# A two-layer recurrence: two more chunks projected in plain fp32, two roundings moved to VectorE, and the work put in a new order

## What was changed

NATIVE goes from 2 to 4, so chunks 2 and 3 are projected by plain fp32 matmuls, in 8 pieces rather than 24, and lose their split_x1 and x1_rest. VectorE instead of ScalarE rounds the first weight and the x of n = 4. The transposes of the second weight stand between the first and the second products of the first gate, those of the third weight stand ahead of gates(1, 1) rather than after transpose_x(4). ScalarE's split of the third weight and of Wx stands ahead of split_x(3). The DMA additions on GpSimd's queue, the pieces of the projections and the operations of VectorE are put in another order; by_suffix(0), for one, follows some 20 operations later, and by_suffix(4), decay(2, 0) and the prefixes and decays of later chunks are moved by a few places. The core of the diff:

```diff
-NATIVE = 2
+NATIVE = 4
...
+        ROUNDED = (4,)
...
+        def x_rounded(engine, n):
+
+            if n in ROUNDED:
+                engine.wait_ge(x_hi_by_dve, ROUNDED.index(n) + 1)
+            else:
+                engine.wait_ge(x_hi_ready, n + 1 - sum(m < n for m in ROUNDED))
+
+        def weight_rounded(engine, g):
+
+            if g:
+                engine.wait_ge(wt_hi_ready, g)
+            else:
+                engine.wait_ge(wt_first_ready, 1)
...
         SPLIT_AFTER = [{},
-                       {3: ((2, 0),), 4: ((2, 1),)},
-                       {1: ((3, 0),), 2: ((3, 1),)},
-                       {0: ((4, 0),), 1: ((4, 1),), 7: ((5, 0),)},
-                       {0: ((5, 1),), 7: ((6, 0), (6, 1))},
-                       {7: ((7, 0),)},
-                       {0: ((7, 1),)},
+                       {},
+                       {},
+                       {0: ((4, 0),), 1: ((4, 1),), 7: ((5, 0), (5, 1))},
+                       {6: ((6, 0), (6, 1))},
+                       {7: ((7, 0), (7, 1))},
+                       {},
                        {}]
...
-        PIECES = [{27: 3, 31: 5},
-                  {23: 4, 25: 1, 27: 6, 28: 4, 30: 3, 31: 6},
-                  {15: 4, 19: 2, 22: 3, 23: 2, 24: 3, 27: 3, 28: 2, 31: 5},
-                  {11: 2, 15: 4, 18: 1, 19: 3, 21: 1, 23: 4, 25: 1, 27: 2, 28: 1, 31: 5},
-                  {7: 3, 11: 2, 15: 4, 19: 2, 23: 3, 27: 2, 31: 8},
-                  {7: 5, 11: 2, 12: 1, 15: 4, 19: 2, 23: 4, 27: 2, 31: 4},
-                  {7: 4, 11: 2, 15: 4, 19: 2, 23: 4, 26: 1, 27: 3, 31: 4},
+        PIECES = [{27: 1, 30: 1, 31: 6},
+                  {15: 1, 19: 1, 23: 2, 26: 1, 29: 1, 31: 2},
+                  {7: 1, 11: 1, 15: 1, 19: 1, 23: 1, 27: 1, 31: 2},
+                  {11: 2, 15: 5, 16: 1, 19: 3, 23: 4, 27: 2, 31: 7},
+                  {3: 1, 7: 3, 11: 2, 15: 4, 19: 2, 23: 4, 27: 3, 29: 1, 31: 4},
+                  {3: 2, 7: 3, 11: 1, 15: 3, 19: 2, 23: 4, 27: 2, 31: 7},
+                  {3: 2, 7: 4, 11: 2, 15: 4, 19: 2, 23: 4, 27: 2, 31: 4},
                   {}]
...
             split_x(0)
-            split_w(0)
             split_w(1)
             split_x(1)
             sigmoids(0)
             inverses((0,))
             split_x(2)
             sigmoids(1)
+            split_w(2)
+            layer1_weight()
             split_x(3)
             sigmoids(2)
-            split_x(4)
             inverses((1, 2,))
             sigmoids(3)
-            split_w(2)
-            layer1_weight()
             first_state()
...
+            def round_x(n):
+
+                dve.wait_ge(xt_in_psum, n + 1)
+                nc.vector.tensor_copy(x_hi[:, chunk_of(n)], ps[:, XT:XT + 2]).then_inc(x_hi_by_dve, 1)
...
+            def round_first_weight():
+                dve.wait_ge(wt_in_psum, 1)
+                nc.vector.tensor_copy(wt_hi[:, 0], ps[:, WT[0]].rearrange("p (a h) -> p a h", a=HALVES))\
+                    .then_inc(wt_first_ready, 1)
...
+            round_first_weight()
             weight_split(0)
             chunk_split(0)
             weight_split(1)
...
             suffix(0, 3)
+            i_by_den(0)
             suffix(0, 2)
+            weight_split(2)
+            layer1_weight_rest()
+            chunk_split(3)
             suffix(0, 1)
+            suffix(0, 0)
             denominator(1)
-            chunk_split(3)
-            suffix(0, 0)
-            i_by_den(0)
-            by_suffix(0)
             denominator(2)
+            round_x(4)
             chunk_split(4)
-            i_by_den(1)
             ratio(1)
             ratio(2)
...
+                    if g == 0 and parts == "lo hi":
+                        transpose_w(1)
...
             transpose_x(0)
             transpose_w(0)
-            transpose_w(1)
             gates(0, 0)
             transpose_x(1)
             gates(0, 1)
             gates(1, 0)
             transpose_x(2)
+            transpose_w(2)
             gates(1, 1)
             transpose_x(3)
             gates(2, 0)
             gates(2, 1)
             transpose_x(4)
-            transpose_w(2)
+            gates(3, 0)
+            gates(3, 1)
             transpose_cond()
-            gates(3, 0)
             transpose_x(5)
-            gates(3, 1)
```

More of the change, by code:

```diff
@@ L77, in build @@
         wt_in_psum = sem("wt_in_psum")
+        wt_first_ready = sem("wt_first_ready")
         wt_hi_ready = sem("wt_hi_ready")
@@ L82, in build @@
         x_hi_ready = sem("x_hi_ready")
+        x_hi_by_dve = sem("x_hi_by_dve")
         x_lo_ready = sem("x_lo_ready")
@@ L186, in build @@
                      {},
-                     {3: ((6, 0),), 5: ((6, 1),)}]
+                     {2: ((6, 0),), 5: ((6, 1),)}]
         STEP_ORDER = (((0, 0), (1, 0), (0, 1), (1, 1)), ((0, 0), (0, 1), (1, 0), (1, 1)))
@@ L195, in build @@
                       {},
-                      {7: 2, 15: 2, 19: 1, 23: 3}]
-        PIECES = [{27: 3, 31: 5},
[6 rows of a table removed]
+                      {7: 3, 11: 1, 19: 1, 23: 3}]
+        PIECES = [{27: 1, 30: 1, 31: 6},
[6 rows of a table added]
                   {}]
@@ L279, in _ @@
             whole_x(1)
-            whole_x(3)
[L281 to L286, removed]
+            whole_x(2)
+            whole_x(4)
+            whole_x(6)
+            whole_x(7)
+            out_sum(0, 0)
+            whole_x(5)
+            whole_x(3)
             out_sum(1, 0)
@@ L291, in _ @@
             out_sum(2, 1)
+            out_sum(3, 0)
             out_sum(3, 1)
-            out_sum(3, 0)
             out_sum(4, 0)
@@ L444, in _ @@
         def _(dve):
+            def round_x(n):
+                dve.wait_ge(xt_in_psum, n + 1)
+                nc.vector.tensor_copy(x_hi[:, chunk_of(n)], ps[:, XT:XT + 2]).then_inc(x_hi_by_dve, 1)
             def chunk_split(n):
-                dve.wait_ge(x_hi_ready, n + 1)
+                x_rounded(dve, n)
                 c = chunk_of(n)
@@ L449, in chunk_split @@
                     .then_inc(x_lo_ready, 1)
+            def round_first_weight():
+                dve.wait_ge(wt_in_psum, 1)
+                nc.vector.tensor_copy(wt_hi[:, 0], ps[:, WT[0]].rearrange("p (a h) -> p a h", a=HALVES))\
+                    .then_inc(wt_first_ready, 1)
             def weight_split(g):
-                dve.wait_ge(wt_hi_ready, g + 1)
+                weight_rounded(dve, g)
                 nc.vector.tensor_tensor(wt_lo[:, g], ps[:, WT[g]].rearrange("p (a h) -> p a h", a=HALVES),
@@ L652, in layer1_weight_rest @@
             def layer1_weight_rest():
-                dve.wait_ge(wt_hi_ready, 4)
+                dve.wait_ge(wt_hi_ready, 3)
                 nc.vector.tensor_tensor(wx_lo[:, :, :], wx_f[:, :, :], wx_hi[:, :, :].bitcast(F32), ALU.subtract)\
@@ L690, in _ @@
             suffix(1, 3)
-            i_by_den(2)
             suffix(1, 2)
-            weight_split(2)
             suffix(1, 1)
+            suffix(1, 0)
+            i_by_den(1)
+            suffix(2, 7)
             chunk_split(5)
-            suffix(1, 0)
-            suffix(2, 7)
+            by_suffix(0)
             suffix(2, 6)
+            denominator(3)
+            denominator(4)
             suffix(2, 5)
-            denominator(3)
             suffix(2, 4)
             suffix(2, 3)
-            denominator(4)
-            by_suffix(1)
-            chunk_split(6)
+            i_by_den(2)
             suffix(2, 2)
             suffix(2, 1)
+            chunk_split(6)
+            suffix(2, 0)
             ratio(3)
-            suffix(2, 0)
+            i_by_den(3)
             suffix(3, 7)
             suffix(3, 6)
+            i_by_den(4)
             suffix(3, 5)
@@ L714, in _ @@
             suffix(3, 3)
-            layer1_weight_rest()
             suffix(3, 2)
+            chunk_split(7)
             suffix(3, 1)
@@ L722, in _ @@
             suffix(4, 5)
+            denominator(5)
+            denominator(6)
             suffix(4, 4)
@@ L726, in _ @@
             suffix(4, 1)
-            chunk_split(7)
+            by_suffix(1)
             suffix(4, 0)
[L729 to L732, removed]
             ratio(5)
@@ L739, in _ @@
             suffix(5, 2)
-            i_by_den(5)
             suffix(5, 1)
@@ L743, in _ @@
             suffix(5, 0)
+            i_by_den(5)
             suffix(6, 7)
@@ L756, in _ @@
             suffix(7, 6)
-            by_suffix(6)
             suffix(7, 5)
             suffix(7, 4)
+            by_suffix(6)
+            suffix(7, 3)
             i_by_den(7)
-            suffix(7, 3)
             suffix(7, 2)
@@ L773, in _ @@
             decay(0, 4)
+            prefix(0, 3)
             plus_decay(0, 0)
-            prefix(0, 3)
             decay(0, 5)
             first_layer(0, 0)
+            by_suffix_first(1)
             decay(0, 6)
-            by_suffix_first(1)
+            product_first(1)
             decay(0, 7)
-            product_first(1)
+            prefix(0, 4)
             decay(1, 0)
```

(139 more changed lines are left out.)

## The computation

```python
forget_gate = sigmoid(x @ W_f.T + b_f);  input_gate = sigmoid(x @ W_i.T + b_i)
gate_sum = forget_gate + input_gate + 1e-8
candidate = x @ W_h.T + b_h
log_cumprod = cumsum(log(forget_gate / gate_sum + 1e-8), axis=1)
hidden = cumsum(exp(log_cumprod[:, -1:] - padded[:, :-1]) * (input_gate / gate_sum) * candidate, axis=1)
x = x + hidden + exp(log_cumprod) * cond[:, None, :]
# second layer, 64 steps one after the other
h[t] = tanh(x[:, t] @ Wx + b + h[t-1] @ Wh)
out = x + h
```

## Where the time went without the edit

| what | value |
|---|---|
| time, median of 3 runs | 181.6 us |
| profiled execution | 182.52 us, span 180.7 us |
| TensorE matmul busy | 168.6 us (93%) |
| TensorE weight loads busy | 150.7 us (83%) |
| VectorE busy | 138.9 us (77%) |
| ScalarE busy | 114.3 us (63%) |
| mean granted clock of TensorE | 0.996 |
| chain that ended last | PE 68%, ACT 12%, DVE 11%, DMA 3% |

### Its profile

How to read it: one execution, slowest core, us unless ns; L and a number is a source line. 1 busy time by engine, 2 the same in 40 slices (tenths; PEclk the granted TensorE clock), 3 DMA queues, 4 the chain that set the end, 5 groups by cost and what they waited for, 6 DMA issues and landing times.

```text
span 180.7 us, 3033 instructions
## 1 busy us (share of the span) xinstructions
PE 168.6 (93%) x1107; PEld 150.7 (83%) x1107; DVE 138.9 (77%) x297; ACT 114.3 (63%) x232; POOL 24.6 (14%) x28
## 2 busy tenths in 40 slices
PE   6599999979999999998999999999999999999980
PEld 6488788858888888886998889898999999999970
DVE  0055399499999999999999999999999999720050
ACT  6229996999999898946333263645555564744550
POOL 1000000000000002133420041222014222222000
PEclk9999999999999999999999999999999999999998
DMA  4998350440000000949997007457359968949436
GB/s 110 219 252 192 88 140 10 117 112 0 4 2 0 0 0 0 189 91 189 198 203 126 1 6 113 58 73 123 59 97 136 161 87 128 143 59 153 72 68 170
DMA packets 34991, 17.84 MB, mean 99 GB/s; under 512 B 27232, under 2 KB 32800, under 8 KB 34976
## 3 DMA queue, kind: packets, MB, share of 16 engines
q0 software_dynamic: 4960, 7.87, 26.6%
q1 hardware_dynamic: 28928, 9.77, 26.1%
q10 hardware_dynamic: 1088, 0.00, 0.4%
HBM read 5.57 MB, written 4.19 MB: 54 GB/s over the span
## 4 chain that ended last, share of the span: by engine, by line
PE 68%; ACT 12%; DVE 11%; DMA 3%; issue 3%; SPq 1%; DVEq 0%
PE ps L1118 34%; PE ps L969 17%; PE ps L1089 10%; PE ps L1097 4%; DMA h_t<-in_L_cond_W_i 3%; ACT den L335 3%; PE ps L957 3%; DVE suf L501 2%; ACT den L338 2%; ACT L332 2%; DVE q_s L472 2%; DVE h_t L501 1%; ACT q_s L327 1%; ACT x_hi L312 1%; ACT h_t L363 1%
## 5 line engine op out<-in xcount | busy, mean ns | idle before, releaser
L1118 PE MATMUL ps<-h_t,wh_f 128*128 128x128 f32 x504 | 70.4, 279 | 1.3 <-ACT h_t L363 1.1
L1118 PEld LDWEIGHTS ps<-h_t,wh_f 128*128 128x128 f32 x504 | 62.7, 191 | 4.8 <-ACT h_t L363 3.7
L363 ACT ACTIVATE h_t<-ps,bias 128x64 f32<-128x64 f32 x112 | 32.8, 314 | 40.5 <-PE ps L1118 36.9
L969 PE MATMUL ps<-x_hi,wt_lo 128*128 128x512 f32 x96 | 37.1, 396 | 1.2 <-ACT r_d L327 1.2
L969 PE MATMUL ps<-x_hi,wt_hi 128*128 128x512 f32 x96 | 36.6, 391 | 0.0
L969 PE MATMUL ps<-x_lo,wt_hi 128*128 128x512 f32 x96 | 31.9, 390 | 0.0
L275 POOL DMA_DIRECT2D den<-h_t x14 | 16.8, 1266 | 62.6 <-ACT h_t L363 62.6
L969 PEld LDWEIGHTS ps<-x_hi,wt_lo 128*128 128x128 f32 x96 | 18.0, 188 | 5.2 <-issue 1.6
L969 PEld LDWEIGHTS ps<-x_lo,wt_hi 128*128 128x128 f32 x96 | 18.0, 188 | 3.9
L969 PEld LDWEIGHTS ps<-x_hi,wt_hi 128*128 128x128 f32 x96 | 17.9, 188 | 3.5
L569 DVE SCALAR_TENSOR_TENSOR r_d<-r_d 128x128 f32<-128x128 f32 x64 | 18.1, 283 | 0.1
(11 more groups left out here) (71 smaller groups left out, 220.2 us busy)
## 6 DMA issues: line engine op xcount, KB each, us to landing
x_rows<-in_x SPq DMA_DIRECT2D x16, 256.0 KB, 4.3
x_lo<-x_hi POOLq DMA_DIRECT2D x8, 512.0 KB, 6.0
den<-h_t POOLq DMA_DIRECT2D x14, 256.0 KB, 4.5
out_x<-x_rows SPq DMA_DIRECT2D x50, 64.0 KB, 2.3
out_x<-x_rows SPq DMA_DIRECT2D x2, 256.0 KB, 4.0
out_x<-x_rows SPq DMA_DIRECT2D x2, 192.0 KB, 2.8
h_t<-in_L_cond_W_f SPq DMA_DIRECT2D x1, 256.0 KB, 5.4
h_t<-in_L_cond_W_i SPq DMA_DIRECT2D x1, 256.0 KB, 6.3
```

What stands on the lines that cost most here:

```text
L363: nc.scalar.activation(h, z, ACT.Tanh, bias=bias[:, 3, a:a + 1]).then_inc(h_ready, 1)
L969: last = nc.tensor.matmul(to, w[:, dk, rows], v[:, c, dk], start=opens and dk == 0 and k == 0, stop=closes and dk == 1 and k == len(pairs) ...
L1118: return nc.tensor.matmul(bank[:, :, cols(t // 2)], wh_f[:, dk, a * P:(a + 1) * P], twice, start=False, stop=dk == 1, skip_group_check=True)
```

## Timing with the edit

New time over old: 0.9893, so faster.

The changed kernel takes 180.09 us (median of 4 runs, 179.63 to 180.19) against 181.68 us (181.5 to 181.79): 1.59 us less. The ratio is 0.9893, with a 95% interval of 0.987 to 0.9915. The profiled execution of the changed kernel took 180.14 us, near its median; the one of the kernel before took 182.52 us, 0.8 us above its own. So times are compared by the medians and ratios, and the two traces by distances within one execution.

The account below looks back on a forecast made before the run. The prediction added two stages: TensorE, ScalarE and VectorE together up to about 86 us, then tanh steps with TensorE nearly always busy. Gains of 1.1 and 0.3 us sum to 1.4 us less: 180.2 us, range 178.7 to 181.6 us.

Parts of the forecast that it names:

- the first stage: TensorE, ScalarE and VectorE together up to about 86 us, before the tanh steps: 1.1 us less.
- the second stage: The tanh steps, where TensorE is nearly always busy: 0.3 us less, counted with later chunks.
- The start: Start of the first stage: gains little, TensorE's wait until 8.96 us becoming one until about 8.85 us.
- The middle: First stage, n = 4 rounding moves into VectorE's 2.37 us idle time: inverses, sigmoids and gates about 1.1 us earlier.
- VectorE's new order: Full VectorE stretch to first stage's end: starts about 2 us earlier, takes over 2.4 us, sheds 1.4 us of splits.
- The tanh stage: Tanh steps: plain fp32 adds 0.6 us for each of two chunks; earlier pieces fill steps, chunk 1 at 11.5 us.
- The other way: Moved VectorE work makes x1 of chunks 2 and 3 late, 1.2 us added TensorE time: 182.2 us; slower 0.13.

## Afterwards

### Why the prediction was right

**The cause of the gain.** About 1.2 of the 1.6 us come from two moves together: ScalarE no longer rounds one chunk's x (n = 4) between its sigmoids and the table load for the next inverses (logarithm and exponential), and TensorE transposes the next chunk's x behind both gates of n = 3 and not between them. In the kernel before, 1.22 us lie between the end of these sigmoids (29.34 + 0.69 = 30.03 us) and the load (31.25 us): the rounding, 1.02 us, and a short wait for TensorE's transposes. In the changed kernel the load follows in 0.02 us. From this load to the first result of the first layer, which starts the tanh steps, it is 54.2 us in either kernel, so the shift arrives whole. The changed kernel with that rounding put back on ScalarE had the load at 31.23 us, that first result at 85.42 us instead of 84.02, and took 181.34 us, 0.2% below the kernel before (interval from 0.5% below to 0.1% above). With the rounding moved to VectorE and the transposes left between the gates, the kernel before took 181.61 us against 181.84; with both moves and nothing else 180.86 us against 182.06. The rest comes from the tanh stage: with its changes alone the kernel took 181.42 us against 181.84 (0.3%, interval 0.08 to 0.52%), and in the traces the stretch from the first result to the last copy is 0.5 us shorter.

**Shape of the sum.** The prediction gave the first stage 1.1 us and the second 0.3 us, 180.2 us in all, from 181.6. The kernel with only the first stage changed took 180.61 us against 181.84, 1.2 us less; the traces show 0.5 us for the second stage. Both terms were right in sign and order and a little small; 180.09 us was measured, from 181.68.

**The start.** The prediction expected little from rounding the first weight on VectorE and moving the second weight's transposes: TensorE waited until 8.96 us for the second weight and was now to wait until 8.85 us for the rounded x. It did go on at 8.85 us, but what it waited for was the first weight, which VectorE had rounded at 8.71 us; x had been rounded by 8.32 us. That the two figures agree is luck. Nor do they stand for the same work: the first products began at 9.48 us before and at 8.85 us after, and then the second weight's transposes, now behind them, took most of this back, so that the next chunk's transposes began at 12.15 us instead of 12.34. Over eight traced kernels, four with each start, the sigmoids of n = 2 end at 29.76 to 30.03 us with the old one and at 29.64 to 29.90 us with the new one: the difference of the means, 0.1 us, is less than the spread of either. So the judgement that the start gains little held.

**The middle.** The prediction let ScalarE's inverses come 1.1 us earlier and VectorE fill its idle time with the rounding. Both happened; VectorE's rounding took 1.22 us and lay in an idle time of 2.37 us. The rounding on ScalarE took 1.02 us; with the wait in front of it, the term is 1.2 us.

**The step that was missing.** The prediction took it that this shift passes to the end of the stage by itself. It does not. VectorE rounds and then splits, so the split ends about 1 us later, and TensorE, which transposed the next x between the two gates of n = 3, needs the bank that the split reads. The kernel before with the rounding moved and nothing else had its load 1.44 us earlier and its first result of the first layer only 0.7 us, and gained 0.2%: TensorE waited 0.77 us. With the transposes also placed behind both gates, as the change has them, it took 180.86 us against 182.06, 0.7% less. The changed kernel with this one placement undone waited 0.92 us there, had that first result 0.56 us later and took 180.73 us. The prediction named neither this wait nor the cure in the diff; without the cure its term for the first stage would have come out at about half, so its size is in part luck.

**VectorE's new order.** The prediction balanced 2.4 us of work taken over in the full stretch against 1.4 us of weight splits moved out of it, a cost of 1.0 us, and a start 2 us earlier. VectorE's ratio of n = 1 came 2.56 us earlier (36.68 to 34.12 us) and the first result of the first layer 1.46 us, so the balance cost 1.1 us, close to what was worked out. But none of this reordering was worth anything measurable: with the two moves above and VectorE's old order the way from the load to that result took 54.25 us, with the new order 54.18 us.

**The tanh stage.** The prediction paid 0.6 us more TensorE time for each of two chunks in plain fp32 and expected the freed splits to let the pieces begin earlier and fill steps that had none. It had chunk 1 (its steps, among which chunk 2 is projected) at 11.5 us and chunk 2 as it was. Chunk 1 came to 11.57 us (11.67 before) and chunk 2 to 10.95 us (11.05 before), so on balance the plain fp32 pieces, with their new table, made these steps no longer. The new table does begin earlier, in slot 15 rather than 23 of chunk 1 and in slot 7 rather than 15 of chunk 2 (four slots to a step), and TensorE's waits for the last tanh fall from 1.1 us in six to 0.7 us in four, from the first result of the first layer to the last copy. That the old pieces were held back by a late split, as the prediction had it, shows in the trace before: ScalarE ended the split of chunk 2 at 108.05 us (107.43 + 0.62), and its first piece began at 108.11 us. The other 0.3 us of the 0.54 lie in chunks 4 to 6, with 0.2 us in chunk 4 alone, where both kernels project by split products; how much of that is the new tables and how much VectorE having less to do was not separated.

**The other way.** The prediction's way to the other side, that results for chunks 2 and 3 come late, did not arise: TensorE shows no wait for them after the first one. Its 182.2 us were not added up: 181.6 less the first stage's 1.1 and with 1.2 us of added TensorE time gives 181.7, and the lateness had no price of its own.

### What to carry to other kernels

Moving work from one engine to another that is idle at the time pays where the first engine holds up a chain, here a rounding ahead of a table load; find that place in the timeline and not in the busy shares. Then follow the moved result to its next consumer and its buffer: here a split that came 1 us later stalled TensorE by 0.8 us until one transpose was issued later. To tell the parts of a large reordering apart, measure distances between fixed events within one trace, since the time at which one and the same start was over varied by 0.27 us between the traces of four kernels.

### What was not expected

TensorE took on more work in a stage in which it was shown busy nearly all the time, and the stage became shorter; the prediction had counted on that for chunk 1, but not for chunk 2. In chunk 1 TensorE was busy 11.29 of 11.67 us before and 11.37 of 11.57 us after, with 16 fp32 instructions of 0.216 us each in place of 24 products of 0.118 us, 3.46 us for 2.84. The ends of these short pipelined matmuls are modelled, so their busy time may hide steps in which TensorE waits for the last tanh, where a piece of projection costs little; that was not measured by itself.

The price of a plain fp32 piece of 256 columns, two instructions or 0.432 us, is 3.7 times that of one split product of 256 columns, 0.118 us. The Trainium skill (FP8 and Floating Point Precision, section TensorE Precision Notes) gives true fp32 four passes through the array; the trace comes close to it, if a split product counts as one pass, which no run here shows.
